# A mixture-of-experts layer: sorted rows carried as two f16 halves instead of f32

## The edit

The f32 columns of a sorted row (2048 bytes) now hold two f16 vectors of 512: the high part of the normalised value times 1024, and the remainder. In `route` ScalarE writes the high half where it wrote the f32 row, and VectorE, which did nothing there, writes the low half with one more instruction per tile before the tile's buffer is normalised anew. In `experts` TensorE turns both halves with an f16 identity (16 transposes for eight), ScalarE copies the turned high half, VectorE copies the turned low half in place of the subtraction, and the factor 1/1024 goes into the Silu.

```diff
 # route, ScalarE
-                        act.copy(acc[:, t, 0:D], xn[n][:, :]).then_inc(acc_set, 1)
+                        act.activation(acc[:, t, 0:D].bitcast(F16)[:, 0:D], xn[n][:, :], ACT.Copy, scale=ROW_SCALE
+                                       ).then_inc(hi_part_set, 1)
 # route, VectorE
+                moment(dve.tensor_copy(ident_h[:, :], ident[:, :]))
...
+                def low_part(k, n):
+                    t = k * CHUNK + n
+                    dve.wait_ge(hi_part_set, t + 1)
+                    settle(dve)
+                    halves = acc[:, t, 0:D].bitcast(F16)
+                    dve.scalar_tensor_tensor(halves[:, D:2 * D], xn[n][:, :], ROW_SCALE, halves[:, 0:D],
+                                             ALU.mult, ALU.subtract).then_inc(lo_part_set, 1)
+
                 def normalise(k, n):
                     t = k * CHUNK + n
-                    dve.wait_ge(acc_set, t + 1)
+                    dve.wait_ge(lo_part_set, t + 1)
...
+                def swap(k, n):
+                    low_part(k - 1, n)
+                    normalise(k, n)
+
                 for n in range(CHUNK):
                     normalise(0, n)
                 dve.wait_ge(root_set, 2)
                 for n in range(AHEAD):
-                    normalise(1, n)
+                    swap(1, n)
                 with dve.Fori(1, NT // CHUNK - 1) as k:
                     for n in range(AHEAD, CHUNK):
-                        normalise(k, n)
+                        swap(k, n)
                     picks(k - 1)
                     for n in range(AHEAD):
-                        normalise(k + 1, n)
+                        swap(k + 1, n)
                     places(k - 1)
                 last = NT // CHUNK - 1
                 for n in range(AHEAD, CHUNK):
-                    normalise(last, n)
+                    swap(last, n)
                 picks(last - 1)
                 places(last - 1)
+                for n in range(CHUNK):
+                    low_part(last, n)
 # experts, TensorE
                     for n in (0, 1):
-                        turn(pe, ps_x[n], rows[:, n, :], ident[:, :]).then_inc(x_turned, 1)
+                        for m in (0, 1):
+                            for c in range(C):
+                                last = pe.transpose(ps_x[n][:, m, c, :], halves[:, n, m * D + c * P:m * D + (c + 1) * P],
+                                                    ident_h[:, :])
+                        last.then_inc(x_turned, 1)
 # experts, ScalarE
-                    act.copy(x_t[0][:, :, n * P:(n + 1) * P], ps_x[n][:, :].rearrange("p (c r) -> p c r", c=C)
-                             ).then_inc(x_hi_set, 1)
+                    act.copy(x_t[0][:, :, n * P:(n + 1) * P], ps_x[n][:, 0, :, :]).then_inc(x_hi_set, 1)
...
-                        act.activation(s[:, f, :], ps_h[f][:, 0:2 * P], ACT.Silu).then_inc(s_set, 1)
+                        act.activation(s[:, f, :], ps_h[f][:, 0:2 * P], ACT.Silu, scale=1.0 / ROW_SCALE
+                                       ).then_inc(s_set, 1)
 # experts, VectorE
                     dve.wait_ge(x_hi_set, 2 * g + n + 1)
-                    these = slice(n * P, (n + 1) * P)
-                    dve.tensor_tensor(x_t[1][:, :, these], ps_x[n][:, :].rearrange("p (c r) -> p c r", c=C),
-                                      x_t[0][:, :, these].bitcast(F32), ALU.subtract).then_inc(x_lo_set, 1)
+                    dve.tensor_copy(x_t[1][:, :, n * P:(n + 1) * P], ps_x[n][:, 1, :, :]).then_inc(x_lo_set, 1)
```

More of the change, by code:

```diff
@@ L67 @@
 META = 4
+ROW_SCALE = 1024.0
 DW = D + META
@@ L387, in route @@
     pads = keep("pad_rows", [P, 4, DW], F32)
+    ident_h = keep("ident_h", [P, P], F16)
     raw = [[keep(f"w{m}_raw{b}", [P, k, n], F32) for b in (0, 1)] for m, k, n in ((1, C, FF), (2, FF // P, D))]
@@ L426, in route @@
         ps_gate, ps_rank, ps_total = ps("ps_gate", [P, 512]), ps("ps_rank", [P, 512]), ps("ps_total", [P, 512])
-        (gate_loaded, zeroed, const_set, moment_step, var_set, root_set, xn_set, x_turned, x_copied, acc_set, gated,
-         route_step, end_step, gap_set, mark_set, picked_set, ranked, counted, zero_from_set, place_set, scattered,
+        (gate_loaded, zeroed, const_set, moment_step, var_set, root_set, xn_set, x_turned, x_copied, hi_part_set, lo_part_set, gated,
+         route_step, end_step, meta_set, picked_set, ranked, counted, zero_from_set, place_set, scattered,
          sum_set, logits_copied, logits_turned, logits_t_set) = (sem(n) for n in (
              "gate_loaded", "zeroed", "const_set_d", "moment_step_d", "var_set_d", "root_set_d", "xn_set_d",
-             "x_turned_d", "x_copied_d", "acc_set_d", "gated", "route_step", "end_step", "gap_set", "mark_set",
+             "x_turned_d", "x_copied_d", "hi_part_set_d", "lo_part_set_d", "gated", "route_step", "end_step", "meta_set",
              "picked_set", "ranked", "counted", "zero_from_set", "place_set", "scattered", "sum_set",
@@ L493, in _ @@
                         pool.wait_ge(place_set, t // CHUNK + 1)
-                        pool.wait_ge(gap_set, t // CHUNK + 1)
-                        pool.wait_ge(mark_set, t // CHUNK + 1)
-                        pool.wait_ge(acc_set, t + CHUNK + CHUNK)
+                        pool.wait_ge(meta_set, 2 * (t // CHUNK) + 2)
+                        pool.wait_ge(lo_part_set, t + CHUNK + CHUNK)
                     for n in (0, 1):
@@ L565, in _ @@
                 act.sem_inc(x_copied, 2)
-                act.sem_inc(acc_set, CHUNK)
                 with act.Fori(0, NT // CHUNK) as k:
@@ L585, in _ @@
                 dve.sem_inc(gated, CHUNK)
+                dve.sem_inc(lo_part_set, CHUNK)
                 dve.sem_inc(counted, 1)
@@ L656, in picks @@
                     these = bass.ds(k * CHUNK, CHUNK)
-                    dve.tensor_tensor(acc[:, these, D + 2], best[:, :], next_best[:, :], ALU.subtract).then_inc(gap_set, 1)
-                    dve.tensor_copy(acc[:, these, D + 1], best_no[:, :]).then_inc(mark_set, 1)
+                    dve.tensor_tensor(acc[:, these, D + 2], best[:, :], next_best[:, :], ALU.subtract).then_inc(meta_set, 1)
+                    dve.tensor_copy(acc[:, these, D + 1], best_no[:, :]).then_inc(meta_set, 1)
                     dve.wait_ge(picked_set, k + 1)
@@ L743, in _, with experts @@
                 step(dve.tensor_scalar(bounds[:, lead], total[0:1, :], 2.0, None, ALU.add))
-    return bounds, pair_row, pair_mark, raw, raw_loaded
-def experts(nc, sb_in, ps_in, sem, turns, settle, ident, sorted_rows, bounds, pair_row, pair_mark, raw, raw_loaded,
+    return ident_h, bounds, pair_row, pair_mark, raw, raw_loaded
+def experts(nc, sb_in, ps_in, sem, turns, settle, ident, sorted_rows, ident_h, bounds, pair_row, pair_mark, raw, raw_loaded,
             w1, w2, out):
@@ L760, in experts @@
         rows = sb("rows", [P, 2, DW], F32)
+        halves = rows[:, :, :].rearrange("p t d -> p (t d)").bitcast(F16).rearrange("p (t d) -> p t d", t=2)
         meta = sb("row_meta", [P, 4, 2, META], F32)
@@ L769, in experts @@
         primer = sb("primer", [SLOTS, META], F32)
-        ps_x = [ps(f"ps_x_e{n}", [P, 512]) for n in (0, 1)]
+        ps_x = [ps(f"ps_x_e{n}", [P, 512])[:, :].bitcast(F16).rearrange("p (m c r) -> p m c r", m=2, c=C) for n in (0, 1)]
         ps_h = [ps(f"ps_h{f}", [P, 512]) for f in range(FC)]
```

## What the kernel has to compute

```
x = x + gnn(layernorm(x), edges) + mix(layernorm(x))
xn = layernorm(x)
top_logits, top_idx = top_k(xn @ Wg, 2)                 # 8 experts, 2 of them per row
combine = softmax weights of the two, by expert
for e in range(8):
    h = silu(xn @ W1[e]) @ W2[e]                        # 512 -> 256 -> 512
    out = out + combine[:, e] * h
x = x + out
```

## The kernel as it stood

| what | value |
|---|---|
| median of three runs | 2197.17 us |
| profiled execution, own time / span | 2201.71 us / 2200.0 us |
| TensorE busy, share of the span | 1805.4 us, 82% |
| VectorE busy | 1289.0 us, 59% |
| ScalarE busy | 556.2 us, 25% |
| GpSimd busy | 1271.6 us, 58% |
| mean granted TensorE clock | 0.967 |
| route: first normalised tile / first scatter / last scatter issued | 1614.2 / 1641.5 / 1766.2 us |
| `rows<-sorted_rows`, median from issue to landing | 4.8 us |
| share of the loads `rows<-sorted_rows` in the chain that ended last | 8% of the span |

### Its profile

How to read it: one execution, slowest core, us unless ns; L and a number is a source line. 1 busy time by engine, 2 the same in 40 slices (tenths; PEclk the granted TensorE clock), 3 DMA queues, 4 the chain that set the end, 5 groups by cost and what they waited for, 6 DMA issues and landing times. The chain is left out here.

```text
span 2200.0 us, 41890 instructions
## 1 busy us (share of the span) xinstructions
PE 1805.4 (82%) x9801; PEld 1313.9 (60%) x9802; DVE 1289.0 (59%) x2921; ACT 556.2 (25%) x1147; POOL 1271.6 (58%) x1249
## 2 busy tenths in 40 slices
PE   1870788898989999999999799999979058989996
PEld 1860455555655555655665477777756047878885
DVE  2889344444544555555555599999945234555553
ACT  0554111111111111111111122222246024545553
POOL 1311677777777777777777255555537734444443
PEclk9999999999999999999999899999999569999999
DMA  3405777777777777777777333333255747788776
GB/s 139 166 0 214 231 238 234 235 232 238 233 234 233 235 230 232 238 232 234 232 236 220 119 105 110 114 109 106 100 214 205 284 120 150 163 160 167 161 149 123
DMA packets 165833, 405.52 MB, mean 184 GB/s; under 512 B 22827, under 2 KB 26924, under 8 KB 165806
## 3 DMA queue, kind: packets, MB, share of 16 engines
q0 software_dynamic: 86240, 259.79, 43.6%
q1 hardware_dynamic: 66146, 119.79, 16.1%
q10 hardware_dynamic: 13420, 25.65, 3.1%
HBM read 300.80 MB, written 104.34 MB: 184 GB/s over the span
## 5 line engine op out<-in xcount | busy, mean ns | idle before, releaser
L1514 POOL DMA_INDIRECT gathered<-gather_table,src_now x784 | 749.8, 956 | 288.6 <-issue 276.1
L1548 PE MATMUL ps_sum<-gathered,one_hot 128*128 128x512 f16 x1952 | 458.6, 382 | 78.6 <-DMA gathered<-gather_table,src_now 37.1
L1634 DVE TENSOR_SCALAR one_hot<-iota,tile_start,dst_col 128x128 bf16 x976 | 247.2, 336 | 242.3 <-issue 242.3
L1548 PEld LDWEIGHTS ps_sum<-gathered,one_hot 128*128 x1952 | 175.9, 98 | 322.7 <-issue 140.3
L1622 DVE TENSOR_TENSOR acc<-acc,ps_sum x245 | 168.3, 687 | 240.0 <-PE ps_sum L1548 238.2
L866 POOL DMA_INDIRECT out<-y,row_tokens x108 | 169.6, 1570 | 195.5 <-DVE y L1033 161.5
L142 PE MATMUL ps_qv<-w_qkv_thi,xn_tlo 128*128 128x512 f32 x392 | 172.3, 439 | 0.0
L247 POOL TENSOR_TENSOR acc<-proj_t,g 128x512 f32 (+1 forms) x49 | 63.6, 1299 | 170.2 <-DVE g L365 170.2
L142 PE MATMUL ps_qv<-w_qkv_thi,xn_thi 128*128 128x512 f32 x392 | 155.2, 396 | 0.0
L142 PE MATMUL ps_qv<-w_qkv_tlo,xn_thi 128*128 128x512 f32 x392 | 155.0, 395 | 0.0
L132 PE MATMUL ps_x_e<-ident,rows 128*128 128x128 f32 x432 | 61.3, 287 | 99.7 <-DMA rows<-sorted_rows 99.5
(11 more groups left out here) (314 smaller groups left out, 4094.0 us busy)
## 6 DMA issues: line engine op xcount, KB each, us to landing
rows<-sorted_rows SPq DMA_DIRECT2D x55, 516.0 KB, 4.8
gathered<-gather_table,src_now POOLq DMA_INDIRECT x784, 3.7
q_rows<-q ACTq DMA_DIRECT2D x49, 256.0 KB, 3.8
proj_rows<-q_rows SPq DMA_DIRECT2D x49, 256.0 KB, 2.7
out<-acc SPq DMA_DIRECT2D x49, 256.0 KB, 2.0
x_rows_b<-in_x SPq DMA_DIRECT2D x48, 256.0 KB
proj_t<-in_x SPq DMA_DIRECT2D x48, 256.0 KB, 2.9
acc<-in_x ACTq DMA_DIRECT2D x6, 1792.0 KB, 17.2
```

What stands on the lines that cost most here:

```text
L1514: pool.indirect_dma_start(ring[:, g, e, :, :].rearrange("p a d -> p (a d)"), None, table, bass.IndirectOffsetOnAxis(src_now[b][:, g * GE + ...
L1548: last = pe.matmul(ps_sum[:, half, :], one_hot[:, half, e, :], ring[:, g, e, part, :], start=e == 0 and part == 0, stop=e == GE - 1 and pa ...
L1634: last = dve.tensor_scalar(one_hot[:, half, e, :], iota[:, :], start, dst_col[:, bass.ds(at * GE + e, 1)], ALU.add, ALU.is_equal)
```

## Forecast, written ahead of the run

The prediction took GpSimd's scatters to bound routing and the single rows buffer's load, turn and issue to bound the experts stage. Sum: 2197.2 + 3.3 (route) + 0 (experts), about 2200.5 us; range 2194 to 2209 us.

## On the chip

The edit hardly moved the run time (+0.32%).

The changed kernel takes 2205.28 us, the median of twelve runs (2199.23 to 2211.35); the kernel before took 2199.41 us in twelve runs on the same chip. The ratio is 1.0032, 95% interval 1.002 to 1.0045: slower by 7.0 us (0.0032 x 2199.4), with an interval of 4.4 to 9.9 us. The two medians lie 5.9 us apart, inside that interval.

What follows compares the result with a forecast made beforehand.

Steps and rivals of the forecast that it cites:

- The first scatter moves back by 3.3 us: Route stage: four swaps of about 1.3 us replace four normalisations of 1.91 us before the first places, delaying everything 3.3 us.
- VectorE keeps ahead of GpSimd: Route stage: about 0.69 us more per tile brings VectorE's chunk to some 15.5 us, under GpSimd's 18 us.
- The scatters keep their pace of 1.28 us: Route stage: once started, GpSimd's scatters follow each other every 1.28 us, 18 us for a chunk of seven tiles.
- Sixteen f16 transposes take 1.1 us: Experts stage: sixteen f16 transposes take about 0.9 us plus 0.2 us to end, against 1.09 us before; no gain.
- The rival, 0.2 us more for each pair: Experts stage: short transposes miss their column rate, adding 10 us in 50 pairs, giving 2211 us; slower overall had 0.34.
- VectorE's copy is shorter than the subtraction: Experts stage: a copy replaces a subtraction of 0.69 us, but without effect on the time, since TensorE waits for the rows.
- The centre, 2200.5 us: Whole kernel: the forecast time, 2197.2 us plus 3.3 us for the route stage and 0 for the experts stage.
- the room above the centre: Experts stage: over 53 pairs the forecast allowed 4 us less to 6 us more.
- within 0.2%: Whole kernel: no change in time by 0.2%, leaning slower, chance 0.56; faster had 0.10 and slower 0.34.

## Review

### Why the prediction was right, and what it missed

The change made the kernel slower by 7.0 us (ratio 1.0032, interval 1.002 to 1.0045), and the main cause is the one instruction per tile that VectorE got in the route stage, the one that writes the low half. With that instruction alone added to the kernel with f32 rows, the ratio was 1.0028; with the f16 rows and transposes alone, without it, the ratio was 1.0001.

- **The first scatter moves back by 3.3 us, because four swaps, each a low half and a normalisation, stand before the first places.** Right. The four swaps took 5.35 us where four normalisations took 1.95 us, and the first scatter came 3.0 us later, counted from the stage's start. GpSimd's scatters have no slack after it: with the places worked out before the swaps the first scatter returned to 32.06 us of the stage (32.31 us in the kernel before), the stage was 3.3 us shorter than in the changed kernel, and the ratio was 0.9999 (0.9988 to 1.001).
- **VectorE keeps ahead of GpSimd although its work for a chunk of seven tiles grows to some 15.5 us.** Right. The low halves that follow the picks recur every 15.8 us, and a chunk of 14 scatters takes 18 us (126.58 us for 97 of them); no scatter after the first waited for places.
- **The scatters keep their pace of 1.28 us.** This is the step that failed. It counted VectorE's new work only as time of VectorE. The 98 scatters were busy for 98.0 us, not 96.1, and the span from the first to the last went from 124.70 to 126.58 us, 1.9 us on the path. With the extra VectorE instruction alone they were busy 98.5 us, with it taken out 96.1 us. The timeline of the changed kernel shows one such meeting, where L617 is the low half and L499 a scatter:

```profile
1709.56 0.69 DVE L617 SCALAR_TENSOR_TENSOR acc<-xn_d,acc 128x512 f16<-128x512 f32 x1
1709.60 1.48 POOL L499 DMA_INDIRECT sorted_rows<-acc,place  x1 [0.30 <-issue]
...
1711.38 0.96 POOL L499 DMA_INDIRECT sorted_rows<-acc,place  x1 [0.30 <-issue]
```

The scatter began 0.04 us after a low half and took 1.48 us where its neighbour took 0.96. The later in a low half a scatter began, the less it was stretched: those that began 0.40 us into one took 1.14 to 1.15 us, those 0.51 us into one about 1.03. Two that began within 0.02 us of a low half's start were not stretched at all. Of the 3.9 us that the 98 scatters took beyond 0.96 us each, 3.6 us fall to scatters that began during a low half. The Trainium skill, page "SBUF — State Buffer", section "SBUF: two separate sides", says that VectorE and GpSimd share a pair of SBUF ports under an exclusive lock: a VectorE operation in a two-port mode, or one with two SBUF inputs if GpSimd's operation reads SBUF, and a GpSimd operation keep each other out, and whichever starts first has the pair for its whole instruction. This case's trace agrees in part: the scatter pays for most of the rest of the VectorE operation under way when it starts (0.52 us of 0.65 us in the meeting above). But VectorE did not pay in turn: 34 of the 49 low halves began while a scatter ran, and they took 676 to 718 ns, with a median of 686 ns as of all 49. No run here tests the lock apart from other causes.
- **Sixteen f16 transposes take 1.1 us, no gain over eight f32 ones.** Right: 1.07 us for 1.09 us. The rival, 0.2 us more for each pair, did not happen: the medians of all 54 pairs are 1.07 and 1.09 us. From the first load of sorted rows to the end the changed kernel took 422.8 us (2206.4 less 1783.64), the kernel before 421.4 us, and three more kernels with the f16 turn 417.0 to 420.1 us. Single executions differ by up to 5.8 us here, so these sums show neither a gain nor a loss; with the f16 rows and transposes alone the ratio was 1.0001 (0.999 to 1.0011).
- **VectorE's copy is shorter than the subtraction.** Wrong, without effect on the time: 686 ns for both. The Trainium skill, page "VectorE: DVE Perf Modes", section "Why PSUM operands drop a tier", says that an operand in PSUM keeps VectorE from its two-port mode; both instructions read PSUM, and their equal 686 ns agree with it.

The range, 2194 to 2209 us, held the time of 2205.28 us. The centre, 2200.5 us, was low by 4.8 us. Of that, 2.2 us are its start: it counted from 2197.2 us, three runs, and twelve runs of the kernel before have a median of 2199.41 us. Another 1.9 us are the scatters' longer busy time, which the prediction put at nothing; with it the stage's sum is +4.9 us, 3.0 and 1.9. Between that and 7.0 us lie 2.1 us that no run assigns to anything; the interval begins at 4.4 us, so they are not shown to be more than noise. That the time still fell into the range is in part luck: the room above the centre was allowed for the experts stage, and what used it was the scatters. The chance of 0.56 for "within 0.2%" went to an outcome that didn't happen, as the time rose by 0.32%; slower had 0.34.

### What to carry to other kernels

An engine that has time to spare in a stage still doesn't give it free: look at what stands behind the new work in that engine's own program, here the places that release the first scatter, and put the work that releases the bottleneck first. With the places worked out before the four swaps, the same extra instruction cost nothing that could be measured (ratio 0.9999). Representing rows as halves so that the turn is in f16 gained nothing here, where the number of transposes doubles and TensorE waits for the load of the rows.

### What the hardware showed that was not expected

The 98 scatters, 0.96 us each for most, are sensitive to where VectorE stands when one starts. In a kernel that ran all low halves of a group before its normalisations, four low halves back to back took 2.55 us; they lengthened the scatter that started 0.11 us after the first of them by 0.46 us, not by the rest of all four, and a scatter that started at the same instant as such a row took 0.96 us.

In the kernel before, where no low half exists, ten scatters of 98 took longer than 1 us; in the changed kernel 28 did. The traces tell what each of VectorE's two instructions has to do with it. Before the change the scatters took 2.0 us beyond 0.96 us each, and 1.4 us of that fell to the twelve that started during a normalisation. In the changed kernel it was 3.9 us, of which 3.6 us fell to the 33 that started during a low half; only one started during a normalisation alone, and it took 0.96 us. So the low halves did not add to the stretch by the normalisations, they took its place.
